# An open PSUM group for the residual, bf16 bias rows, routing through PSUM, and a new order of work in an eight-core conditional transformer kernel

**Trace summary.** The page is one execution under the profiler, slowest core; times in us unless marked ns, Lnnn a source line. Parts: engine busy times, 40 slices in busy tenths (PEclk is TensorE's granted clock), DMA queues, the critical chain, the costliest instruction groups (busy, mean ns, idle before and its releaser), DMA issues.

```text
span 75.4 us, 2042 instructions; the slowest of 8 cores (74.2 to 75.4 us)
## 1 busy us (share of the span) xinstructions
PE 64.7 (86%) x685; PEld 51.1 (68%) x685; DVE 53.0 (70%) x225; ACT 45.8 (61%) x142; POOL 37.1 (49%) x55
## 2 busy tenths in 40 slices
PE   0009999899999999999999999999999929999970
PEld 0008469474255786466895589899999829999960
DVE  4299558641696978939879877837898999633960
ACT  0611904527599798999983108897966926849000
POOL 7110403209845999029109935637599991324100
PEclk9999999999999999999999999999999999999999
DMA  0998999999999994000000000000000000010001
GB/s 14 245 148 220 267 332 346 296 361 324 353 299 319 350 356 176 0 0 0 0 9 4 0 0 0 0 9 0 0 0 9 0 0 0 4 43 0 0 0 35
DMA packets 3057, 8.52 MB, mean 113 GB/s; under 512 B 472, under 2 KB 1440, under 8 KB 2792
## 3 DMA queue, kind: packets, MB, share of 16 engines
q1 hardware_dynamic: 2820, 8.07, 34.7%
q10 hardware_dynamic: 228, 0.33, 1.7%
HBM read 8.27 MB, written 0.13 MB: 111 GB/s over the span
## 4 chain that ended last, share of the span: by engine, by line
PE 73%; DVE 11%; DMA 6%; issue 4%; POOL 2%; ACTq 1%; DVEq 0%
PE bank L696 11%; DMA sml_sb<-in_smls 6%; PE bank L812 5%; PE bank L813 5%; PE bank L843 5%; PE bank L845 5%; PE bank L844 5%; PE bank L814 5%; PE bank L712 4%; PE bank L689 3%; PE bank L775 3%; PE bank L782 3%; PE bank L839 2%; DVE pT_low L1200 2%; POOL rstd L328 2%
## 5 line engine op out<-in xcount | busy, mean ns | idle before, releaser
L503 ACT ACTIVATE hide<-bank,vec_sb 128x128 f32<-128x128 f32 x64 | 17.6, 382 | 6.2 <-PE bank L814 4.1
L328 POOL TENSOR_TENSOR rstd<-mv,neghalf 128x1 f32<-128x1 f32 x8 | 4.8, 598 | 18.0 <-DVE mv L1148 18.0
L344 POOL TENSOR_TENSOR hide_low<-hide 128x512 bf16<-128x512 f32 x8 | 8.7, 1100 | 8.0 <-ACT hide L503 8.0
L843 PE MATMUL bank<-w_sb,hide 128*128 128x128 bf16 x64 | 11.7, 219 | 0.0
L845 PE MATMUL bank<-w_sb,hide_low 128*128 128x128 bf16 x64 | 11.6, 219 | 0.0
L844 PE MATMUL bank<-w_low,hide 128*128 128x128 bf16 x64 | 11.6, 217 | 0.0
L813 PE MATMUL bank<-hT,w_low 128*128 128x128 bf16 x64 | 11.6, 220 | 0.0
L812 PE MATMUL bank<-hT,w_sb 128*128 128x128 bf16 x64 | 11.6, 220 | 0.0
L814 PE MATMUL bank<-hT_low,w_sb 128*128 128x128 bf16 x64 | 11.5, 217 | 0.0
L463 ACT ACTIVATE probs<-negs,negmax 128x128 f32<-128x128 f32 x32 | 10.2, 392 | 1.2 <-DVE negmax L1191 1.1
L696 PE MATMUL bank<-k_bd,q_g 128*128 128x512 f32 x16 | 10.2, 737 | 0.3 <-DVE k_bd L1177 0.2
(11 more groups left out here) (206 smaller groups left out, 159.4 us busy)
## 6 DMA issues: line engine op xcount, KB each, us to landing
w_sb<-in_experts SPq DMA_DIRECT2D x8, 512.0 KB, 16.9
bias_sb<-in_bias SPq DMA_DIRECT2D x2, 1024.0 KB, 11.3
mat_sb<-in_mats SPq DMA_DIRECT2D x1, 516.0 KB, 16.0
mat_sb<-in_mats SPq DMA_DIRECT2D x1, 256.0 KB, 5.4
sml_sb<-in_smls SPq DMA_DIRECT2D x1, 254.2 KB
mat_sb<-in_mats ACTq DMA_DIRECT2D x1, 240.0 KB, 3.1
mat_sb<-in_mats SPq DMA_DIRECT2D x1, 192.0 KB, 5.6
mat_sb<-in_mats SPq DMA_DIRECT2D x1, 160.0 KB, 6.2
```

The lines of the kernel that those rows point to most:

```text
L344: pool.tensor_tensor(hide_low[:, slot, :], hide[:, slot, :], high(hide[:, slot, :]), ALU.subtract).then_inc(s_hl_pool, 1)
L503: ins = act.activation(hide[:, slot, col], up_bank(n)[:, col], ACT.Relu, bias=vec("exp_b1", e * FC + c, 1))
L843: pe.matmul(down_bank(n), high(hide[:, slot, tok]), high(w2), start=False, stop=False)
```

**Starting point.**

| what | before |
|---|---|
| time, median of 3 runs | 77.25 us (77.23 to 78.1) |
| the profiled execution: its time, and its span | 77.19 us, 75.4 us |
| TensorE busy | 64.7 us, 86% |
| VectorE busy | 53.0 us, 70% |
| ScalarE busy | 45.8 us, 61% |
| GpSimd busy | 37.1 us, 49% |
| granted TensorE clock, mean of the core | 0.998 |
| DMA | 8.52 MB, in the first 31 us of the span |

**Computes.**

```python
x = rotate(x, theta, phi)                                  # per item
x = layernorm(x + up(expert[domain](gelu(down(x)))))       # adapter
# conditional transformer layer
x2 = ln(x) * (1 + scale(t)) + shift(t)
q, k, v = x2 @ Wq + bq, x2 @ Wk + bk, x2 @ Wv + bv         # 16 heads of 8
p = softmax(q @ k.T / sqrt(8) + attention_bias, masked)
x3 = x2 + (p @ v) @ Wo + bo
h = ln(x3) * g2 + beta2
x4 = x3 + gelu2(h @ W1 + b1) @ W2 + b2                     # gelu2(z) = z * sigmoid(1.702 z)
# mixture of experts, 8 experts of 128 -> 512 -> 128, top 2
h = instance_norm(layernorm(x4)) * softplus(gamma(subject)) + beta(subject)
gates = top-2 of softmax(h @ router_w), rescaled to sum 1
y = x4 + sum_e gates[e] * (relu(h @ w1[e] + b1[e]) @ w2[e] + b2[e])
```

**Patch.**

- `attended` leaves the PSUM group of `main(b)` open; `output_start` is gone, and `ff_down` adds to what the bank holds. The transpose of `turn_ff`, in the same bank, is written as a matmul that opens no group.
- The rows `bo` and `b2` are two more rows of the three-way bf16 split of the biases (10 rows at partitions 0, 32 and 64 instead of 8) and are each added by one bf16 matmul. The fp32 rows, the matmuls that made them (`PAIR`) and their copy are gone; `bv` is added by the copy of the turned context.
- Routing: `lead` and `rank` are in PSUM instead of SBUF.
- The style scales are made on GpSimd instead of VectorE, in three operations.
- The small weights are loaded in 80 rows instead of 72, with fewer columns.
- On ScalarE, gelu and adapter_hidden of both items come ahead of the time sines; the style network is done before the queries; the exponential table is loaded ahead of the first exponentials. There is one table load more.
- New orders on TensorE, VectorE, ScalarE and GpSimd.

```diff
-PARTS = 72
+ROWS = E + 2
+PARTS = 64 + ROWS
+SML_ROWS = 80
-    ("sty_w2", 2 * D), ("pick", E), ("b1_rep", 128), ("b2_rep", D), ("row_pair", D), ("ones", S))
+    ("sty_w2", 2 * D), ("pick", ROWS), ("b1_rep", 128), ("rows_rep", D))
...
+        def rank(b):
+            return P[5 + b][:, 408:408 + E]
+        def lead(b):
+            return P[5 + b][:, 0:E * E].rearrange("p (e f) -> p e f", e=E)
...
+            def style_scales():
+                pool.wait_ge(p_style, 2)
+                pool.wait_ge(p_soft, 3)
+                pool.tensor_tensor(gain[:, :], soft[:, 1, :], soft[:, 3, :], ALU.add).then_inc(p_gain, 1)
+                pool.wait_ge(p_gain, 1)
+                pool.tensor_scalar(style_n[:, :], gain[:, :], IN_EPS, -1.0, ALU.add, ALU.mult).then_inc(p_gg, 1)
+                pool.tensor_scalar(style_g[:, :], gain[:, :], IN_EPS, vec("ln_g"), ALU.add, ALU.mult).then_inc(p_gg, 1)
...
-                act.activation(ctxT[:, b, :], CTX_TURNED, ACT.Copy).then_inc(s_ctxT, 1)
+                act.activation(ctxT[:, b, :], CTX_TURNED, ACT.Identity, bias=vec("bv")).then_inc(s_ctxT, 1)
...
             def attended_start(b):
                 pe.matmul(main(b), x2T[:, b, :], ident, start=True, stop=False)
-                pe.matmul(main(b), sml("ones", 1), rows_sb[0:1, :], start=False, stop=False)
+                pe.matmul(main(b), pick[:, E + 1:E + 2].to_broadcast([PARTS, S]), bias_p[:, 128:], start=False, stop=False)
...
-            def output_start(b):
-
-                pe.matmul(main(b), x2T[:, b, :], ident, start=True, stop=False)
-                pe.matmul(main(b), ctxT[:, b, :], mat("Wo"), start=False, stop=False)
-                pe.matmul(main(b), sml("ones", 2), rows_sb[:, :], start=False, stop=False)
...
             def ff_down(b, part):
+                if part == 0:
+                    pe.matmul(main(b), pick[:, E:E + 1].to_broadcast([PARTS, S]), bias_p[:, 128:], start=False, stop=False, skip_group_check=True)
```

The order of ScalarE up to the first exponentials:

```diff
             tables("silu_and_others")
             sines()
-            time_sines()
             subject_out()
-            time_silu()
             tables("gelu_and_others")
             adapter_hidden(0)
+            adapter_hidden(1)
             style_first_out()
-            adapter_hidden(1)
+            tables("silu_and_others")
+            style_second_out()
+            time_sines()
+            time_silu()
+            style_third_out()
             tables("natural_log_exp_and_others")
+            style_values()
+            style_exp()
             queries(0, 0)
+            style_log()
             queries(0, 1)
...
+            tables("exp_and_others")
             values(0)
             exps(0)
```

The order of VectorE around the routing of item 1:

```diff
             mixture_in(1)
             mixture_low(1)
-            gated_sum(2)
+            hidden_low(5)
             logits(1)
...
             route_gates(1)
-            hidden_low(5)
-            gated_sum(4)
-            hidden_low(7)
             gated_sum(5)
+            hidden_low(7)
+            gated_sum(6)
+            gated_sum(7)
             hidden_low(9)
```

The order of TensorE between the attention of item 1 and the experts (`filler` is a matmul on zeros into an unused bank):

```diff
-            turn_style(0)
             pe.wait_ge(p_idle, 1)
             pe.wait_ge(s_max, STEPS * 2)
-            filler(P[0][:, :], 1)
-            context(7)
             filler(P[0][:, :], 3)
             turn_context(1)
+            filler(P[0][:, :], 1)
+            turn_style(0)
             attended_start(1)
+            attended(1)
+            filler(P[0][:, :], 7)
             router(0)
-            attended(1)
+            turn_ff(1)
             expert_up(0)
+            ff_up(1, 0)
             expert_up(1)
+            ff_up(1, 1)
             expert_up(2)
-            turn_ff(1)
             expert_up(3)
-            ff_up(1, 0)
-            ff_up(1, 1)
-            output_start(1)
+            expert_down(0)
+            ff_down(1, 0)
             expert_up(4)
-            ff_down(1, 0)
             ff_down(1, 1)
-            expert_down(0)
             expert_up(5)
+            expert_down(1)
             expert_up(6)
             turn_style(1)
```

More of the change, by code:

```diff
@@ L157, in build @@
         logit = sb("logit", [128, NB, E])
-        lead, tied, ahead = [sb(n, [128, NB, E, E]) for n in ("lead", "tied", "ahead")]
-        rank, rexp = [sb(n, [128, NB, E]) for n in ("rank", "rexp")]
+        tied, ahead = [sb(n, [128, NB, E, E]) for n in ("tied", "ahead")]
+        rexp = sb("rexp", [128, NB, E])
         logmax, weights, share = [sb(n, [128, NB]) for n in ("logmax", "weights", "share")]
@@ L346, in _ @@
             constants()
+            inverse_root(0, 0)
+            masked()
+            inverse_root(1, 0)
             identity()
-            masked()
-            inverse_root(0, 0)
-            inverse_root(1, 0)
             inverse_root(0, 1)
-            biases()
+            weights2_low(0)
             inverse_root(1, 1)
             weights1_low(0)
+            biases()
             weights1_low(1)
-            weights2_low(0)
+            weights2_low(1)
+            weights2_low(2)
             weights1_low(2)
+            weights2_low(3)
             weights1_low(3)
             weights1_low(4)
+            weights2_low(4)
+            weights1_low(5)
+            style_scales()
             inverse_root(2, 0)
-            weights1_low(5)
-            weights2_low(1)
+            weights2_low(5)
+            weights2_low(6)
+            weights1_low(6)
+            weights2_low(7)
+            weights1_low(7)
             inverse_root(3, 0)
-            weights1_low(6)
-            weights2_low(2)
             inverse_root(4, 0)
-            weights1_low(7)
             inverse_root(2, 1)
             hidden_low(0)
-            weights2_low(3)
             hidden_low(2)
             inverse_root(3, 1)
-            weights2_low(4)
+            hidden_low(4)
             inverse_root(4, 1)
-            hidden_low(4)
             hidden_low(6)
-            weights2_low(5)
-            weights2_low(6)
-            weights2_low(7)
             hidden_low(8)
@@ L531, in _ @@
             turned_high(2)
-            queries(1, 0)
+            queries(1, 1)
             turned_high(3)
-            style_exp()
-            queries(1, 1)
             queries(1, 2)
-            queries(1, 3)
[L538 to L544, removed]
+            exps(4)
+            exps(5)
+            context_turned(0)
+            turned_high(4)
+            values(1)
+            queries(1, 3)
+            exps(6)
+            turned_high(5)
             ff_in(0)
-            exps(6)
+            exps(7)
             gate(0, 0)
-            turned_high(5)
             gate(0, 1)
-            exps(7)
             turned_high(6)
@@ L553, in _ @@
             context_turned(1)
+            ff_in(1)
+            route_exp(0)
             hidden(0)
-            route_exp(0)
-            ff_in(1)
+            gate_whole(1)
             hidden(1)
-            gate_whole(1)
             hidden(2)
@@ L746, in turn_ff @@
                 pe.wait_ge(s_n3, b + 1)
-                pe.transpose(side(b), nrm3[:, b, :], ident).then_inc(s_tf, 1)
+                pe.matmul(side(b), nrm3[:, b, :], ident, start=False, stop=True, is_transpose=True, skip_group_check=True
+                          ).then_inc(s_tf, 1)
             def ff_bias(b):
@@ L855, in _ @@
             adapter_out(0)
-            embedding_products()
             style_first()
@@ L860, in _ @@
             adapter_out(1)
+            style_third()
+            embedding_products()
             turn_normed(0)
             masks(0)
-            masks(1)
+            style_products()
             project_k(0)
@@ L866, in _ @@
             project_v(0)
+            masks(1)
             scores(0)
             scores(1)
+            turn_normed(1)
             masks(2)
-            style_third()
+            masks(3)
             scores(2)
+            project_q(1)
             transposes(0)
-            masks(3)
-            style_products()
+            project_k(1)
+            project_v(1)
+            transposes(1)
             scores(3)
-            transposes(1)
-            transposes(2)
-            turn_normed(1)
@@ L879, in _ @@
-            context(0)
             masks(4)
             masks(5)
-            project_v(1)
-            project_q(1)
-            project_k(1)
+            scores(4)
+            transposes(2)
+            context(0)
+            masks(6)
             transposes(3)
             context(1)
-            scores(4)
+            scores(5)
             context(2)
             context(3)
-            scores(5)
+            scores(6)
             turn_context(0)
-            masks(6)
+            transposes(4)
@@ L893, in _ @@
             attended_start(0)
+            attended(0)
             masks(7)
-            attended(0)
-            transposes(4)
-            scores(6)
             transposes(5)
+            scores(7)
             ff_bias(0)
             turn_ff(0)
-            scores(7)
+            transposes(6)
+            context(4)
```

(117 more changed lines are left out.)

76 lines of the change are left out of this document (31 added, 45 removed).

**Outcome.** Run time went down by 4.2%.

The kernel takes 74.28 us (median of 4 runs, 73.97 to 74.56) against 77.67 us for the kernel before beside it (77.23 to 79.11); the ratio is 0.958, with a 95% interval of 0.949 to 0.967. It is about 3.3 us faster. Ratios leave out executions more than 1.5% above the fastest of the same kernel, such as the one of 79.11 us.

A forecast was written before the change was run, and what follows sets the result against it. From the experts' start, once item 0 has passed its layernorms, TensorE's work was taken as the bound. Savings of 2.5 us after and 1.9 us before it gave 77.25 - 4.4 = 72.9 us, 8 times in 10 between 71.4 and 75.0 us.

The forecast's parts named there:

- A term that was in the wrong place: After the experts' start: the fp32 bias row of item 1's attended sum saves about 0.3 us more.
- The residual built a second time: After the experts' start: building item 1's residual anew falls away, 0.85 us, less a bf16 bias row under 0.1 us.
- The wait of 1.57 us: TensorE's only long wait: hidden unit 5's low half put ahead of item 1's routing on VectorE saves 1.4 us of it.
- I count nothing: Routing through PSUM makes VectorE shorter (the comparison took 0.96 us), but no time was counted, only fewer new waits.
- The step that failed: Before the experts' start: table load, item 0's residual, two low halves and earlier adapter overlap and together save 1.9 us.
- The table load: ScalarE's exponential table load of 1.28 us, between two steps of exponentials, moves into an early wait; within the 1.9 us.
- The two low halves: Two low halves of 0.60 us each leave the chain between item 0's statistics and its style; within the 1.9 us.
- The earlier adapter: Before the experts' start: the adapter comes earlier; included in the 1.9 us, with no size of its own.
- Item 0's residual: Before the experts' start: item 0's residual is not rebuilt; included in the 1.9 us, with no size of its own.
- The strongest way to the other side: Fillers, fifth table load and late gates lose 2 us, unit 7 reopens the wait, about 1 us saved: near 78 us.

**Why the prediction was nearly right in sum, and where it was not.**

The forecast was 72.9 us, a gain of 4.4 us: 2.5 us after the experts' start and 1.9 us ahead of it. Measured were 74.28 us and, in the stretches, 3.05 us after the start and 0.4 to 0.5 us ahead of it. That the sum lies so near is in part luck: one part came out 0.6 us too small and the other 1.4 us too large.

**The main cause of the gain is that TensorE, which is the limit from the experts' start on, does less and no longer waits.** From item 0's router to its last matmul it took 26.15 us instead of 29.20 us. In the page of before this stretch holds one wait of 1.57 us and 0.85 us for item 1's residual built a second time, and both are gone. Item 1's product of context and Wo (0.32 us in the chain) now runs ahead of the router. These rows add up to 2.74 us, less 0.06 us for the new bf16 bias row, so 2.68 us of the 3.05 us; the rest was not traced.

**A term that was in the wrong place.** The forecast took 0.3 us more after the start for the fp32 bias row of item 1's first residual sum. In the kernel before that row ran ahead of item 0's router (42.99 us; the router at 43.65 us, after a wait of 0.18 us for VectorE), so nothing was to be had from it after the start.

**The residual built a second time: right.** The forecast took 0.85 us, less a bias row of under 0.1 us. With the residual rebuilt in the new kernel, with bf16 bias rows, the stretch after the start grew by 0.50 us (two fp32 products of 0.22 us and a bf16 row), and the stretch ahead of item 0's router by 0.40 us. The other 0.35 us per item is the fp32 row of 0.41 us, which became a bf16 row of 0.06 us; that is read from the rows and was not tried by itself.

**The wait of 1.57 us: the size was right, the reason only half.** The forecast gave its end wholly to the new place of one VectorE operation, the low half of hidden unit 5, ahead of item 1's routing. That move made alone in the kernel before gained nothing: the stretch from item 1's router on stayed at 16.5 us, and the wait came back in pieces. In the new kernel the place is needed: put back behind the routing alone, it cost 1.9 us. What had made the wait so long was the routing itself, slowed by GpSimd beside it: in the kernel before the low half ran from 60.71 to 61.65 us, right behind the routing, and TensorE went on at 61.76 us. With GpSimd's weight halves made earlier and nothing else changed, the kernel before took 76.40 us, and the stretch shrank by 1.3 us. The new kernel needs the new place even with a fast routing, since its order of TensorE leaves less time until the low half is used; whether it needs the fast routing too no run tried.

**"I count nothing" for the routing through PSUM: the term was mis-sized.** That part alone in the kernel before gave 76.65 us, a ratio of 0.988 (0.983 to 0.992), 0.85 us of the same stretch. The two parts (PSUM, GpSimd earlier) attack the same slowness: the new kernel has both, and its comparisons take the 0.22 us that either gives by itself. How much of their gains adds up no run shows.

**The step that failed: 1.9 us ahead of the experts' start.** The forecast took them for four things together: the table load of 1.28 us "moves into an early wait", the adapter comes earlier, item 0's residual isn't rebuilt, and two low halves of 0.60 us each leave the chain between item 0's statistics and its style. It took for granted that what leaves item 1's attention and this chain brings the start forward. Item 1's last exponential did come 2.75 us sooner after the first scores, but the router came only 0.4 us sooner after the first loaded data. Along item 0's own chain, in us, medians over the cores:

| part of item 0's chain | before | after |
|---|---|---|
| first loaded data to the turning of the normed input on TensorE (adapter) | 10.35 | 10.12 |
| to the first scores | 2.77 | 3.64 |
| to the input of the feed-forward on ScalarE | 17.56 | 16.96 |
| to the copy of the finished residual on VectorE | 4.55 | 4.32 |
| to item 0's router | 4.12 | 3.92 |

- The table load did move into a wait. In the kernel before, ScalarE waited 1.11 us for the first maxima, and the load now fills that time: in both kernels the first exponentials start 0.33 us after the first maximum is read out. But the place that it left lay among the exponentials of item 1, and item 0's chain between the first scores and the feed-forward got only 0.6 us shorter.
- The two low halves were mis-sized. They stood in the chain as 1.2 us, yet they filled time that VectorE has to wait in any case, for GpSimd's inverse root and for TensorE's turning: from item 0's residual copy to its style statistics it took 1.68 us with them and 1.58 us without, on every core, so 0.1 us.
- The earlier adapter gave nothing clear: 0.2 us here, while other runs with the same order up to there had 10.3 to 10.6 us.
- Item 0's residual gave the 0.4 us measured above.
- The new order costs 0.87 us ahead of the first scores, which the forecast didn't count. TensorE now has the style network's last products (1.01 us) in front of the projection of the keys, here in its timeline:

```profile
14.60 0.47 PE L675 MATMUL bank<-mat_sb,nrm 128*128 128x128 f32 x1
14.86 0.63 PE L703 MATMUL bank<-maskneg,ident_bf 128*128 128x512 bf16 x1
15.43 1.01 PE L662 MATMUL bank<-sty,sml_sb 64*128 64x2 f32 x4
16.37 0.80 PE L680 MATMUL bank<-x2T,mat_sb 128*128 128x128 f32 x2
```

From the transpose of the normed input (L675) to the keys (L680) it takes 1.77 us; in the page of before the same two started at 14.15 and 15.27 us, 1.12 us apart. In the kernel before these products ran among the scores, so part of this is work moved and not work added. That they are what delays the scores was read from the trace and not tried by itself.

An order with item 0's chain put ahead of item 1's attention didn't bring the start forward: item 0's input to the feed-forward came as late after the first scores (16.98 us), and the router came 1.7 us later, mostly for a new wait of 1.19 us that this order opened on VectorE. What sets the experts' start at best stays open.

**The strongest way to the other side** (fillers, the fifth table load and late gates cost 2 us, and unit 7's low half opens the wait again) didn't happen in any part. The load lies in a wait. Item 0's gates start 1.91 us after the input of its feed-forward, against 2.07 us before. The seven fillers in front of item 0's router ended before it was ready: TensorE still waited 0.3 us for VectorE there. Unit 7's low half was made at 59.20 us in 0.68 us with no wait behind it.

**What to carry to other kernels.**

Where one engine is the limit of a stretch, each of its operations that falls away there is worth its full row (0.5 us forecast and found for two fp32 products and a bf16 row), while work saved ahead of the stretch counts only so far as the one chain that opens it gets shorter: the attention ended 2.75 us sooner after its first scores, and the start came 0.4 us sooner. That a row stands in the chain that ended last doesn't price it: two low halves of 0.60 us each left the chain and it got 0.1 us shorter, since other engines' work ran beside them. A wait at the end of a VectorE chain has two cures, another order and shorter operations, and a row that takes 0.96 us in one place and 0.22 us in another tells which to try first: look at what the other engines do beside it. Moving an operation ahead of a slow chain moves the chain back by that operation, so the wait can come back one use later, as it did here.

**What the runs showed of the hardware.**

The routing's comparison on VectorE was slow beside GpSimd's subtractions with both inputs in SBUF, and was not with one input in PSUM. The comparison of 128x64 elements took 0.96 us with both inputs in SBUF and GpSimd busy, 0.23 us with both in SBUF and GpSimd idle, and 0.22 us with one input in PSUM and GpSimd busy. The low half of a hidden unit (128x512, both inputs in SBUF) took 0.68 us alone and 1.26 us beside GpSimd, and three of GpSimd's subtractions took 3.03 us in the kernel before and 3.48 us in the one with the routing in PSUM alone, so both sides can lose. In the new kernel GpSimd alone lost: the two engines began a low half at the same time, VectorE's took 0.68 us, and GpSimd's took 1.59 us instead of 1.04 us:

```profile
59.20 0.68 DVE L1317 TENSOR_TENSOR hide_low<-hide 128x512 bf16<-128x512 f32 x1
59.20 1.59 POOL L359 TENSOR_TENSOR hide_low<-hide 128x512 bf16<-128x512 f32 x1 [3.38 <-ACT hide L518]
```

The Trainium skill, "SBUF — State Buffer", section "Who interferes with whom", says that a VectorE instruction with two SBUF inputs contends with a GpSimd instruction that reads SBUF, and that one with at most one SBUF input, outside the two-port modes, doesn't; these traces agree, with 0.96 and 0.22 us. One input in SBUF alone was no safeguard, though: with GpSimd's weight halves made earlier in the kernel before, a scaling of a 128x2 tile by a column, both in SBUF, took 1.08 us beside one of them and 0.22 us without. In which mode it ran no run shows.

Not expected was how much a short operation loses: the 128x64 comparison lost 0.73 us, more than three times its own length, while it stood beside GpSimd operations of 1.0 us each. The Trainium skill, "SBUF — State Buffer", section "SBUF: two separate sides", says that the shared ports are locked for a whole instruction; two comparisons that each last about as long as one GpSimd operation agree with that.

The granted clock of TensorE stayed at its full level (2.4 GHz, 1.00 in the rows of all but short stretches) in both kernels, with four fillers and with eleven, so the clock explains no part of the difference. It fell in the run with item 0's chain put first: on the slowest core it was 1.00 until 42.5 us, 0.50 to 0.53 (the level of 1.2 GHz) until 46.0 us and 1.00 again from there, and seven fillers took 2.28 us instead of the 1.67 us of another core. TensorE had stood idle for 0.95 us and then 0.27 us just before; the other core had the same two waits and kept 1.00.
